# Last block of a fused kernel: heads summed ahead of the division, experts added up on TensorE

## The edit

The gamma product and the sum over the heads come ahead of the division by the standard deviation, so that division and beta act on 4 values per row in place of 16. The squares are computed by ScalarE. GpSimd divides gamma by 16 and sums beta over the heads in the earlier block, behind its gathers. The maximum and its subtraction come ahead of the ranking. ScalarE scales expert 3 alone and VectorE experts 0, 1 and 2. TensorE adds the four experts by multiplying each with the f32 identity into one PSUM bank per group, and VectorE adds the bank to `h`. There are five groups of 5, 8, 8, 7 and 5 tiles with a store each. Ahead of them TensorE executes 56 matmuls of the bf16 identity with itself (128 x 512) into a bank that nobody reads.

```diff
--- before.py
+++ after.py
@@ -1891,7 +1891,7 @@
     edges_in, edge_step, left_found = sem("e_edges_in"), sem("e_edge_step"), sem("e_left_found")
     all_left, flagged = sem("e_all_left"), sem("e_flagged")
     values_made, made, counted, cnt_kept, cnt_in = (sem("e_" + s) for s in ("values_made", "made", "counted", "cnt_kept", "cnt_in"))
-    zeroed, started = sem("e_zeroed"), sem("e_started")
+    zeroed, started, beta_step = sem("e_zeroed"), sem("e_started"), sem("e_beta_step")
     gathered = [sem(f"m_gathered_{g}") for g in range(GROUPS)]
     hot_made, turned, hotT_kept, hot32_made = (sem("m_" + s) for s in ("hot_made", "turned", "hotT_kept", "hot32_made"))
     looked, multiplied, selected, step, weighable, weights, val_made, spread_made, added = (
@@ -1938,6 +1938,13 @@
             for g in range(GROUPS):
                 for c in range(GC * g, GC * g + GC):
                     pool.indirect_dma_start(rows_[:, c, :], None, tab, bass.IndirectOffsetOnAxis(ap=srci[:, c:c + 1], axis=0)).then_inc(gathered[g], 16)
+
+            pool.wait_ge(loaded, 96)
+            pool.tensor_scalar(gamma, gamma, 1.0 / HE, None, ALU.mult)
+            pool.tensor_tensor(beta[:, 0:FE], beta[:, 0:FE], beta[:, FE:2 * FE], ALU.add).then_inc(beta_step, 1)
+            for n in (2, 3):
+                pool.wait_ge(beta_step, n - 1)
+                pool.tensor_tensor(beta[:, 0:FE], beta[:, 0:FE], beta[:, FE * n:FE * n + FE], ALU.add).then_inc(beta_step, 1)
 
         @block.tensor
         def _(pe):
@@ -2494,7 +2501,8 @@
 
 def combine_experts(m, prod, own, t1, bg, gamma, beta):
 
-    nc, a, sem, ps, h3 = m["nc"], m["a"], m["sem"], m["ps"], m["h3"]
+    nc, a, sem, ps, h3, ident = m["nc"], m["a"], m["sem"], m["ps"], m["h3"], m["ident"]
+    identb = m["identb"]
     outE = m["outE"]
     ar = Arena(m["arena"][:, m["left_at"]:])
 
@@ -2505,33 +2513,51 @@
     shared, ready = sem("g_shared"), sem("g_ready")
 
 
-    THIRD = NT // 3
+
+
+    GROUPS = (range(0, 5), range(5, 13), range(13, 21), range(21, 28), range(28, NT))
+    PREPARED = FE
     sc = k3(ar.take(P, NT * FE), k=NT)
     rank = k3(ar.take(P, NT * FE), k=NT)
     first = k3(ar.take(P, NT * FE), k=NT)
     one = [k3(ar.take(P, NT), k=NT) for _ in range(2)]
     ex = k3(ar.take(P, NT * FE), k=NT)
+    scaled = k3(ar.take(P, NT * HE), k=NT)
     o4 = outE.rearrange("p (k e d) -> p k e d", k=NT, e=FE)
 
     with nc.Block() as block:
         @block.scalar
         def _(act):
             act.wait_ge(pgate, 1)
+            act.activation(own[:, :, 0:HE], prod[:, :, 0:HE], ACT.Square).then_inc(pgate, 1)
+            act.wait_ge(pgate, 3)
             act.activation(one[1], one[1], ACT.Sqrt).then_inc(pgate, 1)
-            act.wait_ge(pgate, 3)
-            act.activation(ex, sc, ACT.Exp, scale=1.0 / FE).then_inc(pgate, 1)
-            act.wait_ge(ready, FE + 2)
-            for r in range(3):
-                for e in (2, 3):
-                    for k in range(THIRD * r, THIRD * r + THIRD):
-                        last = act.activation(o4[:, k, e, :], o4[:, k, e, :], ACT.Identity, scale=ex[:, k, e:e + 1])
-                    last.then_inc(shared, 1)
+            act.wait_ge(pgate, 5)
+            act.activation(ex, ex, ACT.Exp, scale=1.0 / FE).then_inc(pgate, 1)
+            act.wait_ge(ready, PREPARED + 1)
+            for tiles in GROUPS:
+                for k in tiles:
+                    last = act.activation(o4[:, k, FE - 1, :], o4[:, k, FE - 1, :], ACT.Identity, scale=ex[:, k, FE - 1:FE])
+                last.then_inc(shared, 1)
+
+        @block.tensor
+        def _(pe):
+
+            idle = ps[:, 7, :].rearrange("p (i c) -> p i c", i=4)
+            for _ in range(56):
+                pe.matmul(idle, identb[:], identb[:].rearrange("p (o c) -> p o c", o=1).broadcast_to([P, 4, P]), start=True, stop=True)
+            for g, tiles in enumerate(GROUPS):
+                pe.wait_ge(ready, PREPARED + 2 + g)
+                for e in range(FE):
+                    if e == FE - 1:
+                        pe.wait_ge(shared, g + 1)
+                    last = pe.matmul(ps[:, 2 + g, 0:D * len(tiles)], ident[:], o4[:, tiles.start:tiles.stop, e, :], start=(e == 0), stop=(e == FE - 1))
+                last.then_inc(pgate, 1)
 
         @block.gpsimd
         def _(pool):
             for e in range(FE):
                 pool.memset(rank[:, :, e:e + 1], float(FE - 1 - e)).then_inc(ready, 1)
-            pool.tensor_scalar(gamma, gamma, 1.0 / HE, None, ALU.mult).then_inc(ready, 1)
 
         @block.vector
         def _(dve):
@@ -2563,55 +2589,58 @@
             chain(dve.tensor_tensor(agg, agg, vecs(bg), ALU.add))
             chain(dve.tensor_reduce(one[0], agg, X, ALU.add))
 
-            chain(dve.scalar_tensor_tensor(agg, agg, float(HE), per_row(one[0], HE), ALU.mult, ALU.subtract))
-            sq = own[:, :, 0:HE]
-            chain(dve.tensor_tensor(sq, agg, agg, ALU.mult))
-            chain(dve.tensor_reduce(one[1], sq, X, ALU.add))
+            dve.scalar_tensor_tensor(agg, agg, float(HE), per_row(one[0], HE), ALU.mult, ALU.subtract).then_inc(pgate, 1)
+            dve.wait_ge(pgate, 1)
+
+            chain(dve.tensor_tensor(scaled, agg, vecs(gamma), ALU.mult))
+            chain(dve.tensor_reduce(sc, scaled.rearrange("p k (h e) -> p k e h", e=FE), X, ALU.add))
+            dve.wait_ge(pgate, 2)
+            chain(dve.tensor_reduce(one[1], own[:, :, 0:HE], X, ALU.add))
             dve.tensor_scalar(one[1], one[1], 1.0 / HE ** 3, EPS, ALU.mult, ALU.add).then_inc(pgate, 1)
-            dve.wait_ge(ready, FE + 1)
-            chain(dve.tensor_tensor(agg, agg, vecs(gamma), ALU.mult))
-            dve.wait_ge(pgate, 2)
+            dve.wait_ge(pgate, 4)
             chain(dve.reciprocal(one[0], one[1]))
-            chain(dve.tensor_tensor(agg, agg, per_row(one[0], HE), ALU.mult))
-            chain(dve.tensor_tensor(agg, agg, vecs(beta), ALU.add))
-            chain(dve.tensor_reduce(sc, agg.rearrange("p k (h e) -> p k e h", e=FE), X, ALU.add))
-
+            chain(dve.tensor_tensor(sc, sc, per_row(one[0], FE), ALU.mult))
+            chain(dve.tensor_tensor(sc, sc, vecs(beta[:, 0:FE]), ALU.add))
+            chain(dve.tensor_reduce(one[0], sc, X, ALU.max))
+            dve.tensor_tensor(ex, sc, per_row(one[0], FE), ALU.subtract).then_inc(pgate, 1)
+
+            dve.wait_ge(ready, PREPARED)
             for apart in range(1, FE):
                 c = FE - apart
                 chain(dve.tensor_tensor(first[:, :, 0:c], sc[:, :, 0:c], sc[:, :, apart:], ALU.is_ge))
                 chain(dve.tensor_tensor(rank[:, :, apart:], rank[:, :, apart:], first[:, :, 0:c], ALU.add))
                 chain(dve.tensor_tensor(rank[:, :, 0:c], rank[:, :, 0:c], first[:, :, 0:c], ALU.subtract))
-            chain(dve.tensor_reduce(one[0], sc, X, ALU.max))
-            dve.tensor_tensor(sc, sc, per_row(one[0], FE), ALU.subtract).then_inc(pgate, 1)
-            dve.wait_ge(pgate, 4)
+            dve.wait_ge(pgate, 6)
             chain(dve.scalar_tensor_tensor(ex, rank, 1.5, ex, ALU.is_lt, ALU.mult))
             chain(dve.tensor_reduce(one[0], ex, X, ALU.add))
             chain(dve.reciprocal(one[1], one[0]))
             chain(dve.tensor_tensor(ex, ex, per_row(one[1], FE), ALU.mult))
             dve.sem_inc(ready, 1)
 
-            for r in range(3):
-                tiles = slice(THIRD * r, THIRD * r + THIRD)
-                for e in range(FE):
-                    if e < 2:
-                        share = ex[:, tiles, e:e + 1].broadcast_to([P, THIRD, D])
-                        chain(dve.tensor_tensor(o4[:, tiles, e, :], o4[:, tiles, e, :], share, ALU.mult))
-                    else:
-                        dve.wait_ge(shared, 2 * r + e - 1)
-                    chain(dve.tensor_tensor(h3[:, tiles, :], h3[:, tiles, :], o4[:, tiles, e, :], ALU.add))
-                dve.sem_inc(fin, 1)
+            def add(g):
+                tiles = slice(GROUPS[g].start, GROUPS[g].stop)
+                dve.wait_ge(pgate, 6 + g + 1)
+                src = ps[:, 2 + g, 0:D * len(GROUPS[g])].rearrange("p (k d) -> p k d", d=D)
+                dve.tensor_tensor(h3[:, tiles, :], h3[:, tiles, :], src, ALU.add).then_inc(fin, 1)
+
+            for g, group in enumerate(GROUPS):
+                tiles = slice(group.start, group.stop)
+                for e in range(FE - 1):
+                    share = ex[:, tiles, e:e + 1].broadcast_to([P, len(group), D])
+                    last = dve.tensor_tensor(o4[:, tiles, e, :], o4[:, tiles, e, :], share, ALU.mult)
+                last.then_inc(ready, 1)
+                if g > 0:
+                    add(g - 1)
+            add(len(GROUPS) - 1)
 
         @block.sync
         def _(sp):
             out = a["out"].rearrange("b s d -> (b s) d").rearrange("(k p) d -> p k d", p=P)
-            for r in range(3):
-                tiles = slice(THIRD * r, THIRD * r + THIRD)
-                sp.wait_ge(fin, r + 1)
+            for g, group in enumerate(GROUPS):
```

(7 more changed lines are left out.)

## The program it belongs to

```python
# N = 4 * 1056 rows, HEADS = NUM_EXPERTS = 4, TOP_K = 2
agg = segment_sum(msg, dst).reshape(N, 16) + b_gat
scores = layernorm(agg, ln_gamma, ln_beta).reshape(N, 4, 4).mean(1)   # mean over heads
topk_s, topk_i = top_k(scores, 2)
w = softmax(topk_s)
for ei in range(4):
    g = where(topk_i == ei, w, 0).sum(-1)
    out += g[..., None] * (gelu(x @ W1[ei] + b1[ei]) @ W2[ei] + b2[ei])
h = h + out
```

## The kernel as it stood

| what | value |
|---|---|
| median of 3 runs | 1248.52 us (1248.4 to 1257.06) |
| the profiled execution | 1251.03 us, its span 1249.2 us |
| busy in the whole span | PE 84%, DVE 77%, ACT 39%, POOL 19% |
| last matmul before the end | 1202.48 to 1207.06 us |
| first VectorE instruction of `combine_experts` | 1211.79 us |
| shares ready, first scaling by ScalarE | 1228.01 us |
| last addition on VectorE ends | 1245.71 us |
| stores of 352 KB each | 3, 3.0 us from issue to landing |
| VectorE passes over 128x132, 128x33 | 0.30 us; reciprocal of 128x33 0.37 us |
| nine rank steps (99, 66 and 33 elements) | 1223.13 to 1225.54 us |
| last four gate steps | 1226.57 to 1227.92 us |
| granted clock of TensorE in 1040 to 1055, by 5 us | 0.50, 0.62, 1.00; busy 5.00 of 5 in each |

### One profiled run, no edit

The page is one execution under the profiler, slowest core; times in us unless marked ns, Lnnn a source line. Parts: engine busy times, 40 slices in busy tenths (PEclk is TensorE's granted clock), DMA queues, the critical chain, the costliest instruction groups (busy, mean ns, idle before and its releaser), DMA issues. The chain is left out here.

```text
span 1249.2 us, 26444 instructions
## 1 busy us (share of the span) xinstructions
PE 1043.6 (84%) x10529; PEld 578.1 (46%) x10529; DVE 957.6 (77%) x2122; ACT 488.3 (39%) x907; POOL 241.8 (19%) x302
## 2 busy tenths in 40 slices
PE   4988589999999898999995899987977889578850
PEld 3322344555554554545453633334435444477640
DVE  0778467988998888889865878872468996699977
ACT  3210144445544343434342567652102344432215
POOL 0000540000010000000001300000000677777400
PEclk9999588999999999999997799995996687799985
DMA  6001010000000000000001184500011111011101
GB/s 208 37 1 68 16 68 2 2 3 2 2 2 2 2 2 2 2 3 2 2 2 60 31 173 94 128 19 3 1 48 17 11 10 10 9 10 10 6 2 35
DMA packets 42447, 34.54 MB, mean 28 GB/s; under 512 B 25411, under 2 KB 40003, under 8 KB 41300
## 3 DMA queue, kind: packets, MB, share of 16 engines
q1 hardware_dynamic: 37204, 31.18, 9.9%
q0 software_dynamic: 5120, 1.65, 1.8%
HBM read 14.66 MB, written 4.94 MB: 16 GB/s over the span
## 5 line engine op out<-in xcount | busy, mean ns | idle before, releaser
L1197 DVE CUSTOM_DVE_ANT_0 ps<-ps,arena 128x512 f32<-128x512 f32 (+3 forms) x384 | 209.0, 594 | 67.1 <-PE ps L937 66.6
L1123 ACT ACTIVATE arena<-ps 128x512 f32<-128x512 f32 (+1 forms) x320 | 160.0, 552 | 241.2 <-PE ps L962 241.1
L951 PE MATMUL ps<-arena 32*128 32x256 f32 (+1 forms) x1280 | 186.9, 399 | 6.0 <-ACT arena L1123 3.5
L937 PE MATMUL ps<-arena 32*128 32x512 f32 (+3 forms) x768 | 173.9, 550 | 13.2 <-DVE arena L1197 10.6
L1940 POOL DMA_INDIRECT arena<-node_table,arena x160 | 152.2, 951 | 55.5 <-issue 48.5
L951 PEld LDWEIGHTS ps<-arena 32*128 32x128 f32 x1280 | 109.3, 190 | 72.5 <-issue 42.7
L878 POOL TENSOR_SCALAR_AFFINE_SELECT arena<-arena 128x512 f32<-128x512 f32 x64 | 39.1, 634 | 452.0 <-ACT arena L1123 452.0
L997 PE MATMUL ps<-arena 128*32 128x256 f32 (+1 forms) x1280 | 98.5, 380 | 5.7 <-POOL arena L878 4.9
L1550 DVE TENSOR_SCALAR arena<-ps 128x704 bf16<-128x704 f32 x96 | 85.2, 890 | 22.2 <-PE ps L1460 21.3
L1001 PE MATMUL ps<-arena 128*32 128x256 f32 (+1 forms) x1280 | 94.7, 367 | 0.0
L1517 ACT ACTIVATE arena<-ps 128x704 bf16<-128x704 f32 x96 | 72.6, 757 | 35.0 <-PE ps L1460 34.9
(11 more groups left out here) (311 smaller groups left out, 1763.4 us busy)
## 6 DMA issues: line engine op xcount, KB each, us to landing
arena<-arena SPq DMA_DIRECT2D x60, 176.0 KB, 4.4
arena<-in_L_tok_d_gamma_batched SPq DMA_DIRECT2D x4, 1024.0 KB, 8.1
arena<-node_table,arena POOLq DMA_INDIRECT x160, 2.4
arena<-arena SPq DMA_DIRECT2D x24, 88.0 KB, 2.2
xT<-in_L_ffn_edge_index SPq DMA_DIRECT2D x2, 1024.0 KB, 8.1
out_h<-h SPq DMA_DIRECT2D x3, 352.0 KB, 3.0
arena<-in_x SPq DMA_DIRECT2D x4, 256.0 KB, 7.7
edge_keys<-arena SPq DMA_DIRECT2D x1, 1024.0 KB, 3.9
```

Of the source, the lines that this page charges most:

```text
L937: last = pe.matmul(to[:, hd % 2, at:at + wd], qu[r, P * j:P * j + P], ku[r, lo:lo + wd], start=(at == 0), stop=True, skip_group_check=True)
L951: pe.matmul(to[0:r, hd % 2, at:at + wd], ku[d, P * j:P * j + r], qu[d, lo:lo + wd], start=(at == 0), stop=False, skip_group_check=True)
L1123: made = act.activation(to[:, x, 0:at + wd], src[:, x, 0:at + wd], ACT.Exp, scale=unit)
L1197: reduced = dve.tensor_tensor_reduce(tile, tile, distance[:, first:first + wd], 1.0, most if lo > 0 else -3e38, ALU.add, ALU.max, most)
```

## Measured

New time over old: 0.9955, so close to no change.

The changed kernel took 1249.46 us (median of 42 runs, 1240.42 to 1281.63), the kernel before 1253.39 us over as many runs (1247.93 to 1278.03). The ratio is 0.9955, with a 95% interval of 0.9937 to 0.9973: 0.45% faster, or 5.6 us of 1253.39 (3.4 to 7.9). It leaves out the executions that took over 1.5% longer than the fastest of the same kernel, and so differs from the quotient of the two medians. The forecast started from the three runs of before, 1248.52 us; the ratio makes 1242.9 us of them, inside the stated range, while the raw median of 1249.46 lies 1.2 us above it, since the kernel before itself came out 4.9 us higher over 42 runs than over three.

What follows compares the result with a forecast made beforehand. The prediction took the last 37 us to be set by VectorE, then VectorE and ScalarE, with TensorE the limit of the new additions. Savings of 3.1 + 0.9 - 0.5 = 3.5 us gave 1245.0 us, range 1242.2 to 1248.3.

Steps and rivals of the forecast that it cites:

- The gate: Last block, up to the experts' shares: squares on ScalarE, shorter passes, no gamma wait; shares at 1225.3 not 1228.0, 2.7 us saved.
- TensorE sets the end of the sum: Expert additions: VectorE's work falls to about 12.5 us, TensorE's 8448 columns take 15.1 us and become the limit, ending near 1242.6.
- The clock: Before the additions: the 56 matmuls, clock rising after 4 to 6 us, end at 1226.5 to 1227.6, delaying them up to 0.9 us.
- the deduction of 0.5 us: Amount taken off the forecast saving, after the statement that the 56 matmuls may delay the additions by up to 0.9 us.
- The last store: End of the kernel: the last store is 160 KB in place of 352 and about 0.9 us shorter.
- The strongest way to slower: Additions: clock stays at or falls to 0.50, they take 30 us, end near 1260 us; slower by over 1% had 0.02.
- The sum: Whole saving forecast: 3.1 us earlier last addition, plus 0.9 for the store, less 0.5, gives 3.5 us.

## Looking back

### Why the prediction was right, and where its terms were off

**Main cause.** The kernel became 0.45% faster (0.9955, interval 0.9937 to 0.9973; 5.6 us) because its last block (counted from its first VectorE instruction to the end), whose parts all lie on the path to the end, became 5.06 us shorter: 37.41 us before, 32.35 after, one trace each. Of that 2.75 us are the shorter gate (to the moment at which the experts' shares are ready), 1.32 us the sum of the experts, and 0.99 us the last store, now of 160 KB in place of 352. With the new gate alone the block took 34.59 us; with the new sum alone, and TensorE kept busy up to it, 35.22 us. The two gains, 2.82 and 2.19, add up to 5.01 of the 5.06.

**The gate: right.** The forecast was 2.7 us, with the squares hidden on ScalarE, division and beta on 4 values per row in place of 16, and no wait for gamma. The shares came 2.75 us sooner. What the forecast counted as one term rests on the move of GpSimd's work (the division of gamma and the sums of beta): with it left in the last block, and all else changed, the shares came 17.06 us after the block's start, later than the 16.22 of the kernel before. GpSimd's first arithmetic starts 7.78 us after its memsets there, and the gamma product now stands so early that it would wait 3.60 us for it where it waited 1.05 before. In that execution the shorter VectorE passes alone thus lost 0.84 us, but 0.77 of it is the pause, which was 7.01 us in the kernel before and 6.68 and 7.09 in two others: at 7.01 us they would have brought about nothing, by estimate. Either way the gain of the gate is lost without the move.

**TensorE sets the end of the sum: right, but mis-sized.** The forecast priced 8448 columns at 1.79 ns, from additions of 160 columns at a granted clock of 1.00, 15.1 us in all; they took 14.45 us, 14.45 / 8448 = 1.71 ns per column, at 1.00 as well, with groups of 320 to 512 columns. The chain that ended last runs through them in one piece. From the shares to the last addition the forecast had 17.3 us and the trace 16.38: 0.65 us of that is the price of a column, 0.2 the gaps that the forecast left between the groups on TensorE (15.3 us from first to last addition, of which 15.1 work) and that the trace does not have, and 0.1 a last addition that ends 0.52 us after TensorE (0.6 forecast). The first products took 1.4 us as forecast. The same five groups on VectorE and ScalarE, with no TensorE, took 19.45 us, and the block 35.50: smaller groups cost VectorE more in passes (1.77 us more than in three parts) than they save in the last store (0.86), unless another engine takes the additions. The new sum was not run in three parts, so what the five groups cost or bring TensorE stays open.

**The clock: right in kind, the deduction of 0.5 us wrong.** The forecast feared that the 56 matmuls of the identity would end after the first products and push the additions back. They took 14.27 us and ended at 1228.22, 0.61 us before the additions began, so they cost nothing. The forecast had 14.7 to 15.8 us, with a clock that rises after 4 to 6 us and a price of one matmul that it did not give; the trace has 43 of them in the 9.21 us from 1219 on, 0.214 us each at a clock of 1.00; the first 10, at 0.50, took 4.3 us. From these prices and the same rise, 56 take 14.0 to 15.0 us by estimate, at most 0.1 us longer than the shares and first products (14.9).

That the clock rose in time was luck, as far as the forecast's own source goes. The stretch it named, from 1040 us on in the kernel before, does not show a rise after 4 to 6 us: the clock is 0.50 in the first 5 us, with TensorE busy throughout, and on average 0.62 in the next, so that it rose near 1048.8, and TensorE had been at work since 1035.88, for 12.9 us. With such a rise the 56 would have taken about 18.4 us (56 times 0.214, and half of 12.9), 3.5 us too long, by estimate: nearly the whole gain of the forecast. In the traces with the matmuls it came 4.0 to 5.1 us after their start.

The 56 are not idle work: without them the additions took 16.30 us and the block 34.29, that is 1.94 us more. Their number also fits only this gate: behind the gate of before they ended 2.60 us too early, the clock fell to 0.50 inside the additions, and these took 16.14 us; with 66 of them, 14.45 us. In the last blocks TensorE's clock came back to 1.00 3.8 to 5.1 us after its first matmul, whether that was one of the identity or an addition. Until then it was 0.50, except with the 66 behind the old gate, where it was 1.00 at their start and 0.50 from 0.6 to 4.0 us after it. The 12.9 us of unbroken work at 0.50 from 1035.88 on, in the kernel before, show that it can come back much later.

**The last store: right.** 0.9 us forecast, 0.99 measured.

**The strongest way to slower** (additions at 0.50 throughout, about 30 us for them) did not happen, and not even in the one trace without the 56 matmuls: there the clock came back 3.8 us into the additions. In part it did happen behind the old gate, where the clock fell back inside the additions, but for 3.4 us only.

**The sum.** Forecast 3.5 us, measured 5.06 in the block (5.6 over all runs). The 1.6 us between them: 0.9 in the stretch from the shares to the last addition, 0.5 the delay that did not come, and under 0.1 each in gate and store. All the terms erred in the same direction, cautiously.

### What to carry to other kernels

Before an instruction is moved earlier, ask what it waits for and whether that can move too: here the reordered gate gains 2.75 us only with GpSimd's preparation in an earlier block, and without it came out 0.84 us slower than the old one in the one execution measured. An engine that has been idle can take over work at the end even if it is hardly faster (from the shares to the last addition 16.38 us here, 17.70 before), but ask what its clock will be then (0.50 here without a filler, 1.00 with the 56) and whether the filler lasts until the work is there: with a hole of 2.60 us behind it the additions took 1.69 us longer, with no filler at all 1.85. Small groups shorten the last store, but where the engine that sets the pace pays for them in passes they can cost more: here 0.91 us in all.

### What the runs showed of the hardware

GpSimd pauses for 6.68 to 7.85 us, in all eight traces, before its first arithmetic after the gathers: 7.01 us in the kernel before and 7.78 in the changed one with its work put back, both in the last block behind memsets, and 7.30 us in the changed kernel directly behind the gathers, where it hides under other work. The timeline of GpSimd in the changed kernel:

```profile
1174.75 0.94 POOL L1940 DMA_INDIRECT arena<-node_table,arena  x1 [0.30 <-issue]
1183.00 0.29 POOL L1943 TENSOR_SCALAR arena<-arena 128x16 f32<-128x16 f32 x1 [7.30 <-issue]
1183.35 0.20 POOL L1944 TENSOR_TENSOR arena<-arena 128x4 f32<-128x4 f32 x1
1183.63 0.48 POOL L1947 TENSOR_TENSOR arena<-arena 128x4 f32<-128x4 f32 x2
```

Arithmetic that follows it starts without a pause, 0.06 us behind (1183.00 + 0.29 to 1183.35). Earlier in the kernel before, ahead of its all-reduce and its gathers, a TENSOR_SCALAR began 0.08 us after the CAST ahead of it (136.43 + 1.04 to 137.55), so it is not the price of such an instruction as such. The trace shows nothing in the pause. In the kernel before, the four memsets between the gathers and the division began at 1211.76, 0.03 us ahead of VectorE's first instruction of the block, so they did not wait for such a pause; the cause stays open.

A gap in TensorE's work can lower the clock after the gap is over: behind 2.60 us of idleness it was 1.00 in the gap and 0.50 from 1.4 us into the additions (0.91 = 1.00 on 82% of the 1.70 us). Gaps of 1.66 and 1.79 us left it at 1.00. Between them the length alone does not decide. In the kernel before, 2.21 us of idleness ended at 1035.88 with the clock at 0.50, and it stayed there for 12.9 us of unbroken work (timeline, then windows):

```profile
1035.88 1.97 PE L1950 MATMUL ps<-arena 128*64 128x66 bf16 x64 [2.21 <-DVE arena L2097]
```

```profile
1035.50:1036.00 0.50, 0.12 (x4) 0.12 (x6) 0.50 (x2) 0.00 (x0) 0.34 (x1) 0.50 0.00 0
1040.00:1045.00 5.00, 5.00 (x13) 2.01 (x11) 4.96 (x4) 1.56 (x3) 3.78 (x5) 0.50 0.09 8
1045.00:1050.00 5.00, 5.00 (x74) 2.76 (x74) 4.59 (x13) 1.88 (x3) 3.78 (x5) 0.62 0.11 11
1050.00:1055.00 5.00, 5.00 (x23) 2.23 (x22) 1.32 (x3) 3.24 (x7) 3.78 (x5) 1.00 0.14 15
```

In the kernel without the 56 matmuls the same instructions ran at 1.00 behind 2.20 us of idleness (from 1033.31 on), and at 0.50 soon after they had begun behind 2.27 us (at 1042.11; 0.85 on average up to 1043, then 0.50):

```profile
1033.31:1035.50 2.19, 2.19 (x67) 1.77 (x68) 2.19 (x1) 0.11 (x1) 1.58 (x3) 1.00 0.08 6
1043.00:1045.00 2.00, 2.00 (x26) 1.34 (x22) 1.79 (x7) 0.00 (x0) 1.69 (x2) 0.50 0.15 18
```
